# Routed tiles taken from both ends of their list, scale stores moved to ScalarE and two tiles ahead, seven x slots, and earlier weight splits in a mixture-of-experts layer

## What was changed

- `X_RING` is 7 in place of 5, and only block 7 is loaded into a slot used before.
- The raw weights of group 0 are loaded after x block 2 in place of after x block 0. Groups 1, 2 and 3 are split and stored earlier, and raw group 3 is loaded before the table is read. ScalarE and VectorE still begin with the split of group 0.
- Counters of the split stores are one for each slot and half.
- The scale store is issued by ScalarE, and scales are transposed three tiles ahead of their use in place of two; the DRAM ring of scales has four places in place of three. SyncE waits for the store only ahead of the first scale load of a tile.
- Rows and scales (`load_rows`, `load_sid`) are loaded by separate functions, the scales a tile earlier.
- The table's constants give the tiles as 0, 18, 1, 17, ..., 9; since tiles alternate between the weight slots, slot 0 holds tiles from the front of the list and slot 1 those from its back.

```diff
--- before.py
+++ after.py
@@ -21,9 +21,10 @@
 UNIT = 2 * BANK
 SHARED_CHUNKS = SHARED // P
 SHARED_UNITS = BLOCKS * 2
-X_RING = 5
+X_RING = 7
 XC_RING = 4
 SID_RING = 8
+S_RING = 4
 
 
 BATCHES = BLOCKS // 2
@@ -79,7 +80,7 @@
     cond_dram = nc.dram_tensor("cond_dram", (B, C, C), f32).ap()
     rows_dram = nc.dram_tensor("rows_dram", (ROWS, ROW), f32).ap()
     w_dram = nc.dram_tensor("w_dram", (GROUPS, P, PAIRS, 2, 2, 2 * P), f32).ap()
-    s_dram = nc.dram_tensor("s_dram", (3, GROUP_SIZE, BANK), f32).ap()
+    s_dram = nc.dram_tensor("s_dram", (S_RING, GROUP_SIZE, BANK), f32).ap()
 
     with ExitStack() as ctx:
         def sb(name, shape, dt=f32):
@@ -181,7 +182,7 @@
         cond_stored = sems("cond_stored", 2)
         cond_loaded = sems("cond_loaded", 2)
         shared_stored = sems("shared_stored", X_RING)
-        w_stored = sem("w_stored")
+        w_stored = [sems(f"w_stored{slot}_", 2) for slot in range(2)]
         dummy_stored = sem("dummy_stored")
         out_zeroed = sem("out_zeroed")
         pads_stored = sem("pads_stored")
@@ -189,7 +190,7 @@
         rows_loaded = sems("rows_loaded", 2)
         sid_loaded = sems("sid_loaded", SID_RING)
         w_loaded = [sems(f"w_loaded{slot}_", PAIRS) for slot in range(2)]
-        s_stored = sem("s_stored")
+        s_stored = sems("s_stored", S_RING)
         scale_loaded = sems("scale_loaded", PAIRS)
         out_added = sem("out_added")
 
@@ -273,7 +274,6 @@
 
             sp.dma_start(raw_rest, rest_w).then_inc(rest_loaded, DMA)
             load_x(0)
-            load_raw(0)
             half = B // 2
             sp.wait_ge(cond_gathered, DMA)
             for h in range(2):
@@ -292,8 +292,9 @@
                 if h == 0:
                     sp.dma_start(raw_up, up_w).then_inc(up_loaded, DMA)
                     sp.dma_start(raw_down, down_w).then_inc(down_loaded, DMA)
-            for b in range(2, X_RING):
-                load_x(b)
+            load_x(2)
+            load_raw(0)
+            load_x(3)
             sp.dma_start(bias_sb[:, :], gate_b.rearrange("(a e) -> a e", a=1).to_broadcast([P, EXPERTS]))\
                 .then_inc(bias_loaded, DMA)
             sp.dma_start(ids_sb[:, :], ids).then_inc(consts_loaded, DMA)
@@ -304,6 +305,9 @@
             sp.dma_start(out[TOKENS:TOKENS + BANK, 0:ROW], pad_rows).then_inc(out_zeroed, DMA)
             sp.dma_start(out[TOKENS:TOKENS + BANK, ROW:H], pad_rows[:, 0:H - ROW]).then_inc(out_zeroed, DMA)
 
+            for b in range(4, X_RING):
+                load_x(b)
+
             def store_shared(b):
                 sp.wait_ge(shared_added, b + 1)
                 sp.dma_start(out_rows[:, BT * b:BT * (b + 1), :], x_in[:, b % X_RING, :, :])\
@@ -313,7 +317,7 @@
                 for w in range(2):
                     sp.wait_ge(w_hi, 2 * g + w + 1)
                     sp.wait_ge(w_lo, 2 * g + w + 1)
-                    sp.dma_start(w_dram[g, :, :, w], w_ring[:, g % 2, :, w].bitcast(f32)).then_inc(w_stored, DMA)
+                    sp.dma_start(w_dram[g, :, :, w], w_ring[:, g % 2, :, w].bitcast(f32)).then_inc(w_stored[g % 2][w], DMA)
 
             def next_x(b):
                 sp.wait_ge(shared_stored[b % X_RING], DMA)
@@ -324,12 +328,12 @@
             store_shared(0)
             next_x(0)
             store_shared(1)
-            next_x(1)
             store_split(1)
             load_raw(2)
             store_shared(2)
-            next_x(2)
             store_shared(3)
+            store_split(2)
+            load_raw(3)
 
             row_of, group_of, col_of, need_of = [], [], [], []
 
@@ -344,6 +348,8 @@
                     sp.wait_ge(x_transposed, i - 1)
                 src = rows_dram[bass.ds(row_of[i], BANK), 0:LAT].rearrange("(p j) l -> p j l", j=BT)
                 sp.dma_start(rows_sb[:, i % 2, :, :], src).then_inc(rows_loaded[i % 2], DMA)
+
+            def load_sid(i):
                 if i >= SID_RING:
 
                     sp.wait_ge(out_added, (i - SID_RING + 1) * BT * DMA)
@@ -362,70 +368,58 @@
                 src = w_dram[bass.ds(group_of[i], 1), :, u].rearrange("a p w h c -> (a p) w h c")
                 sp.dma_start(w_ring[:, i % 2, u].bitcast(f32), src, cond=need_of[i]).then_inc(w_loaded[i % 2][u], DMA)
 
-            def store_s(i):
-                sp.wait_ge(s_t_copied, i + 1)
-                sp.dma_start(s_dram[i % 3], s_t[0:GROUP_SIZE, i % 2, :]).then_inc(s_stored, DMA)
-
             def load_scale(i, u):
                 if i > 0:
                     sp.wait_ge(scaled_ready, PAIRS * (i - 1) + u + 1)
-                src = s_dram[i % 3, 2 * u:2 * u + 2, :].rearrange("e t -> (e t)").rearrange("(a n) -> a n", a=1)
+                if u == 0:
+                    sp.wait_ge(s_stored[i % S_RING], (i // S_RING + 1) * DMA)
+                src = s_dram[i % S_RING, 2 * u:2 * u + 2, :].rearrange("e t -> (e t)").rearrange("(a n) -> a n", a=1)
                 sp.dma_start(scale_ring[:, u, :], src.to_broadcast([P, UNIT])).then_inc(scale_loaded[u], DMA)
 
             store_shared(4)
+            store_split(3)
             sp.wait_ge(table_ready, 1)
             for g in range(GROUPS):
                 pad = sp.value_load(table[0:1, T_PAD + g:T_PAD + g + 1], min_val=g * REGION,
                                     max_val=g * REGION + TOKENS)
                 sp.dma_start(rows_dram[bass.ds(pad, BANK), :], pad_rows).then_inc(pads_stored, DMA)
-            store_split(2)
-            load_raw(3)
-            store_shared(5)
-            for i in range(3):
+            for i in range(4):
                 read_table(i)
             for i in range(2):
                 read_group(i)
-            store_split(3)
-            sp.wait_ge(w_stored, 2 * GROUPS * DMA)
+            for slot in range(2):
+                for w in range(2):
+                    sp.wait_ge(w_stored[slot][w], GROUPS // 2 * DMA)
             for u in range(PAIRS):
                 for i in range(2):
                     load_weights(i, u)
-            store_shared(6)
+            store_shared(5)
             sp.wait_ge(pads_stored, GROUPS * DMA)
             sp.wait_ge(dummy_stored, DMA)
             sp.wait_ge(rows_scattered, scatters(BATCHES - 1))
             for i in range(2):
+                load_sid(i)
                 load_rows(i)
+            for i in range(2, 4):
+                load_sid(i)
+            store_shared(6)
             store_shared(7)
-            store_s(0)
-            sp.wait_ge(s_stored, DMA)
+            load_rows(2)
             for u in range(PAIRS):
                 load_scale(0, u)
-            load_rows(2)
             for i in range(X_TILES):
-                more = i + 1 < X_TILES
-                if more:
-                    store_s(i + 1)
-                    sp.wait_ge(s_stored, (i + 2) * DMA)
-                    load_scale(i + 1, 0)
-                    if i > 0:
-                        read_group(i + 1)
-                        load_weights(i + 1, 0)
-                    load_scale(i + 1, 1)
-                    if i > 0:
-                        load_weights(i + 1, 1)
-                if i + 3 < X_TILES:
-                    read_table(i + 3)
-                if more:
-                    load_scale(i + 1, 2)
-                    if i > 0:
-                        load_weights(i + 1, 2)
-                if i + 3 < X_TILES:
-                    load_rows(i + 3)
-                if more:
-                    load_scale(i + 1, 3)
-                    if i > 0:
-                        load_weights(i + 1, 3)
+                for u in range(PAIRS):
+                    if u == 3 and i + 4 < X_TILES:
+                        read_table(i + 4)
+                        load_sid(i + 4)
+                    if u == 3 and i + 3 < X_TILES:
+                        load_rows(i + 3)
+                    if i + 1 < X_TILES:
+                        if u == 0 and i > 0:
+                            read_group(i + 1)
+                        load_scale(i + 1, u)
+                        if i > 0:
+                            load_weights(i + 1, u)
             sp.wait_ge(out_added, X_TILES * BT * DMA)
 
         @block.gpsimd
@@ -607,17 +601,18 @@
                     pe.wait_ge(scores_ready, BLOCKS)
                     pe.wait_ge(rank_read, BATCHES)
                 else:
-                    pe.wait_ge(s_t_copied, i + 1)
+                    pe.wait_ge(s_t_copied, min(i + 2, X_TILES))
                 for j in range(BT):
                     last = pe.transpose(t_banks[:, 0, j * P:(j + 1) * P], rows_sb[:, i % 2, j, :], ident[:, :])
                 last.then_inc(x_transposed, 1)
 
             def transpose_s(i):
                 pe.wait_ge(sid_loaded[i % SID_RING], (i // SID_RING + 1) * DMA)
-                pe.wait_ge(x_hi_ready, max(1, i))
-                pe.wait_ge(x_lo_ready, max(1, i))
-                if i == 1:
-                    pe.wait_ge(s_t_copied, 1)
+
+                pe.wait_ge(x_hi_ready, max(1, i - 1))
+                pe.wait_ge(x_lo_ready, max(1, i - 1))
```

(53 more changed lines are left out.)

## The program it belongs to

```python
cond = jnp.einsum('bct,bcd->bdt', x, cond_weights[itok])        # x (128, 32, 256)
x2 = cond.reshape(-1, 256)                                     # 4096 tokens
scores = sigmoid(x2 @ gate_w.T)                                # 32 experts in 4 groups
sb = scores + gate_bias
# best 2 of 4 groups by the sum of each group's two largest sb, then the 8 largest sb inside them
wsel = scores[topi] / scores[topi].sum() * 2.5                 # cw: zero for experts not chosen
x_lat = x2 @ fc1_w.T                                           # 128 values per token
h = relu(x_lat @ w1[e].T) ** 2 * cw[:, e]                      # per expert, 128 wide
routed = (sum over e of h @ w2[e]) @ fc2_w.T
shared = relu(x2 @ shared_up_w.T) ** 2 @ shared_down_w.T       # 512 wide
out = x + shared + routed
```

## The kernel as it stood

| | before |
|---|---|
| time, median of 3 (lowest to highest) | 529.13 us (527.48 to 531.74) |
| the profiled execution's own time | 535.87 us |
| its span | 534.1 us |
| TensorE matmul busy (PE) | 437.9 us, 82% |
| TensorE weight load busy (PEld) | 373.8 us, 70% |
| VectorE busy (DVE) | 308.7 us, 58% |
| ScalarE busy (ACT) | 283.3 us, 53% |
| GpSimd busy (POOL) | 197.6 us, 37% |
| mean granted TensorE clock | 0.894 |

### One profiled run, no edit

One profiled execution on the slowest core, in us unless ns is written; L12 is line 12 of the kernel. 1 busy time (PEld: TensorE's weight loads), 2 busy tenths in 40 slices (PEclk: granted clock), 3 DMA queues, 4 the chain that ended last, 5 costly groups with the idle time before them and its releaser, 6 DMA issues.

```text
span 534.1 us, 7101 instructions
## 1 busy us (share of the span) xinstructions
PE 437.9 (82%) x2340; PEld 373.8 (70%) x2340; DVE 308.7 (58%) x494; ACT 283.3 (53%) x343; POOL 197.6 (37%) x158
## 2 busy tenths in 40 slices
PE   8699897966999823279999879999799769999960
PEld 8689797856888733157888768888578658888840
DVE  2159474572579230148777657788647556777830
ACT  3144262642456150047777657777747565777730
POOL 4000563700564700000544334344544234444554
PEclk9789697996999957599999989999979888999985
DMA  5990313281212938677888998989999998997543
GB/s 199 252 347 15 111 57 105 70 276 47 85 58 92 339 135 295 233 227 248 211 184 219 306 305 256 229 222 253 264 267 246 312 223 242 219 232 196 133 56 40
DMA packets 69974, 104.20 MB, mean 195 GB/s; under 512 B 20425, under 2 KB 49610, under 8 KB 69346
## 3 DMA queue, kind: packets, MB, share of 16 engines
q1 hardware_dynamic: 55778, 87.88, 50.1%
q0 software_dynamic: 14160, 15.87, 18.1%
HBM read 98.04 MB, written 30.96 MB: 242 GB/s over the span
## 4 chain that ended last, share of the span: by engine, by line
PE 52%; DMA 21%; DVE 10%; ACT 6%; issue 5%; SPq 4%; POOL 1%; POOLq 0%; DVEq 0%; ACTq 0%
PE h_banks L637 17%; PE y_banks L658 15%; DMA w_ring<-w_dram 6%; PE t_banks L541 5%; PE h_banks L579 5%; DMA s_dram<-s_t 4%; PE t_banks L676 3%; DMA res<-in_experts_raw 2%; PE h_banks L519 2%; DVE act_lo L931 2%; DMA rows_sb<-rows_dram 2%; PE t_banks L622 2%; PE y_banks L597 2%; DMA out_x<-x_in 2%; DMA rows_sb<-in_cond_w,cond_sb 1%
## 5 line engine op out<-in xcount | busy, mean ns | idle before, releaser
L488 POOL DMA_INDIRECT out_x<-res,sid_sb x76 | 124.2, 1634 | 216.0 <-DMA out_x<-res,sid_sb 105.1
L1142 DVE SCALAR_TENSOR_TENSOR scaled<-h_banks,cond_bd 128x1024 f32<-128x1024 f32 x76 | 92.9, 1222 | 75.2 <-PE h_banks L637 67.5
L931 DVE TENSOR_TENSOR act_lo<-act_full,act_hi 128x1024 fp32r<-128x1024 f32 x92 | 112.4, 1221 | 40.1 <-ACT act_full L791 29.6
L637 PE MATMUL h_banks<-xc_hi,w_ring 128*128 128x512 f32 x304 | 103.2, 422 | 20.6 <-DMA w_ring<-w_dram 15.6
L467 POOL DMA_INDIRECT rows_dram<-payload,slot_idx x64 | 66.6, 1041 | 90.8 <-DVE payload L1065 72.5
L658 PE MATMUL y_banks<-act_hi,w_ring 128*128 128x512 f32 x304 | 84.7, 401 | 0.0
L812 ACT ACTIVATE act_hi<-scaled 128x1024 fp32r<-128x1024 f32 x76 | 79.9, 1052 | 7.3 <-DVE scaled L1142 6.4
L814 ACT ACTIVATE act_full<-scaled 128x1024 f32<-128x1024 f32 x76 | 79.8, 1049 | 0.0
L637 PEld LDWEIGHTS h_banks<-xc_hi,w_ring 128*128 128x128 f32 x304 | 54.0, 196 | 32.6 <-issue 24.2
L658 PEld LDWEIGHTS y_banks<-act_hi,w_ring 128*128 128x128 f32 x304 | 59.1, 195 | 13.4 <-ACT act_hi L812 0.3
L637 PE MATMUL h_banks<-xc_lo,w_ring 128*128 128x512 f32 x152 | 61.6, 405 | 0.0
(11 more groups left out here) (131 smaller groups left out, 710.1 us busy)
## 6 DMA issues: line engine op xcount, KB each, us to landing
w_ring<-w_dram SPq DMA_DIRECT2D x76, 512.0 KB
cond_bd<-s_dram SPq DMA_DIRECT2D x76, 512.0 KB, 5.5
w_dram<-w_ring SPq DMA_DIRECT2D x8, 1024.0 KB, 6.8
rows_sb<-rows_dram SPq DMA_DIRECT2D x19, 256.0 KB, 6.3
x_in<-in_x SPq DMA_DIRECT2D x8, 512.0 KB, 4.9
res<-in_experts_raw SPq DMA_DIRECT2D x4, 1024.0 KB, 10.2
out_x<-x_in SPq DMA_DIRECT2D x8, 512.0 KB, 3.1
rows_dram<-in_pad_rows SPq DMA_DIRECT2D x5, 328.0 KB, 4.4
```

Source lines behind the costliest of these rows:

```text
L488: pool.indirect_dma_start(out, bass.IndirectOffsetOnAxis(ap=sid_sb[:, i % SID_RING, j, GROUP_SIZE:PER_GROUP], axis=0), res[:, i % 2, j * H ...
L637: last = pe.matmul(h_banks[:, s, m * BANK:(m + 1) * BANK], w, v, start=n == 0, stop=n == 2)
L931: dve.tensor_tensor(act_lo[:, s, :], act_full[:, s, :], act_hi[:, s, :].bitcast(f32), ALU.subtract).then_inc(act_lo_ready, 1)
L1142: dve.scalar_tensor_tensor(scaled[:, u % 2, :], h_banks[:, slot_of["e", n], :], 0.0, scale_ring[:, u, :], ALU.max, ALU.mult).then_inc(scal ...
```

## Forecast, written ahead of the run

TensorE, working in one order and stopped in four places, was taken to bound the kernel. Slots 9.9, splits 7 + 13 and routed stage 15, less 8 for the late load, gave 37 us: 529 to 492 us, range 476 to 508.

## Measured

The edit saved 7.5% of the run time.

| | before | after |
|---|---|---|
| median | 531.59 us (10 runs, 527.48 to 536.65) | 491.79 us (10 runs, 489.67 to 497.58) |
| ratio, with its 95% interval | | 0.9249 (0.9213 to 0.9284) |
| span of the profiled execution | 534.1 us | 489.0 us |
| PE busy | 437.9 us, 82% | 425.2 us, 87% |
| mean granted TensorE clock | 0.894 | 0.925 |

The change made the kernel 7.5% faster. The profiled execution of before was one of its slower ones (535.87 us against the median of 531.59), so the spans differ by more, 45.1 us, than the medians do, 39.8 us.

What follows compares the result with a forecast made beforehand.

Steps and rivals of the forecast that it cites:

- taking tiles from both ends halves the reloads: Routed stage: group changes reload weights about three times from both ends, against about six in list order.
- my term of 15: Routed stage: 15 us back, two thirds of 15.6 us of expert-weight waits and some 5 us of slow matmuls.
- slow matmuls: Routed stage: the TensorE clock fell after reload stalls, six matmuls taking 2.90 us and more; some 5 us back.
- the whole 9.9 us wait for x block 7: TensorE's wait for x: seven slots remove all 9.9 us, block 7 using the slot block 0 leaves early.
- ScalarE's stall on the last raw load: Shared network: splitting weights earlier takes the stall out of its end, counted as 7 of 10.8 us.
- weight loads standing ahead of the first rows: First routed rows: splits stored before the table is read clear these loads away, 13 of 16.8 us back.
- The worry that the last raw load would now stall VectorE in mid-stage: Late fourth raw load holds VectorE, losing all 30 us before the routed stage; near 537 us, slower 0.03.
- The late first raw load: Start: group 0 load issued near 20 us, first projection waits until about 30 us, costing 8 us on the path.

## Looking back

### Why the prediction was right

Forecast: 492 us, 476 to 508. Measured: 491.79 us. The direction and the mechanisms were right; that the sum came out within 1 us is luck, because its terms erred in both directions.

**The main cause of the gain.** The kernel took 39.8 us less, 491.79 against 531.59 us, and most of it comes from the routed stage, where reloads of expert weights no longer leave late. TensorE waited 15.6 us for them in five waits before and never after, and the up matmuls of the 19 tiles spread over 254.1 us in place of 279.6. With the order of the tiles and the path of the scales both taken back in the changed kernel, and nothing else, it took 526.61 us, 34.8 more, and was no faster than the kernel before beside it (526.43). In what comes before that stage, early splits of the weights are worth 17.0 us and two more x slots 7.5 us by the medians (up to 12 by the ratios), less 12.7 us that a late first raw load costs; each is the difference that one edit of the changed kernel made.

**The routed stage: right mechanism, wrong share, too small a size.** I held that taking tiles from both ends halves the reloads, mentioned the store of the scales beside it, and counted 15 us. The reloads went from six to two, not to three, and two parts of the change each cover nearly the same loss. With list order put back alone, the kernel took 492.31 us and the stage 254.0 us, though all four reloads were back. With the order alone in the kernel before, it took 511.57 us, 18.4 us less than before beside it, and the stage 259.6 us. With neither of the two in the changed kernel it took 526.61 us, and the stage 286.5 us. So in the changed kernel it is the path of the scales that saves the stage, and the order on top of it saves 8.39 MB of traffic and no time.

The reason is SyncE's single order of issue: it used to wait for ScalarE's copy of a tile's scales, store them and wait for that store before it issued the next loads. During a reload that 16 KB store landed late: in the kernel before, SyncE's longest wait for one was 5.8 us, and in the kernel with neither part 7.2 us, while one with no reload ahead of it landed in 2.13 us:

```profile
285.83 2.13 DMA s_dram<-s_t
...
373.67 6.21 DMA s_dram<-s_t
```

The next weight loads left late and bunched. Now ScalarE stores two tiles ahead. SyncE's waits for stores fell from 50.8 us to 2.2 us, and its 45.5 us of waits for the copy are gone; instead it is early, and waits 120.3 us for scale slots to come free:

```profile
SPq L373 <- DMA s_dram<-s_t: 50.8, 19, 5.8
SPq L367 <- ACT s_t L827: 45.5, 18, 4.1
```
```profile
SPq L377 <- DVE scaled L1146: 120.3, 56, 3.6
...
SPq L377 <- DMA s_dram<-s_t: 2.2, 1, 2.2
```

The stage's gain, 25.5 us in the two traces, is 10 us over my term of 15. The part mis-sized is TensorE's idle time: I took 10 us of it away, and it fell by 18.2 (from 21.4 to 3.2 us of the stage); for slow matmuls I had 5 us, and TensorE was busy 6.8 us less. I had summed named waits, in part, and not compared the whole stage with 19 undisturbed tiles. How much of the path's gain is the earlier copy and how much is who issues the store was not separated.

On the same point the Trainium skill, page "DMA: Bandwidth & Descriptors", section "Issuing engines are not separate DMA queues", says that issuing from several engines saves only the sequencer's time of starting a transfer, which is usually small. What went away here is not the start, 0.35 us in the row of a store by SyncE, but the waits around it, up to 5.8 us at a time for a landing, in an engine that issues nearly all loads. The same page's "Rules for kernel authors" advise to issue early and wait late, and the traces agree: 50.8 us of waits became 2.2.

**Seven x slots: right, roughly.** The forecast took away the whole 9.9 us wait for x block 7. With five slots put back, the kernel took 499.30 us, 7.5 us more by the medians and about 12 by the ratios to the kernel before, and the first up matmul came 9.8 us later. TensorE's wait for x itself came back at only 3.9 us; where the rest of the cost sits was not shown.

**Earlier splits: right, 20 us forecast against 17.0.** I counted 7 us for ScalarE's stall on the last raw load and 13 us for weight loads standing ahead of the first rows. With the splits put back alone the kernel took 508.83 us; TensorE's wait for the rows went from 7.2 us to 17.6, and that in the shared down matmuls from 6.4 to 16.6. The worry that the last raw load would now stall VectorE in mid-stage came to 3.7 us of ScalarE's time. The 7.2 us that are left for the first rows are a wait on the last scatter: SyncE waits 4.6 us for it and only then issues the loads.

**The late first raw load: right mechanism, too small a size.** The forecast was 8 us. ScalarE still rounds group 0 first, so it idled 21.00 us, and TensorE waited 9.4 us for the first projection. With the load put back right behind the first x block the kernel took 479.08 us, so the cost is 12.7 us. I had put the first rounding at about 30 us, 8 us later than before, and counted nothing behind it. That delay was only 5.0 us, but by the first relu it had become 10.6, because after its idle time TensorE ran 48 latent matmuls at a granted clock of 0.50 in 11.5 us, where the kernel with the early load took 6.7 us for them at 1.00. The page "TensorE: Matmul & The Clock Gate" of the Trainium skill, section "What's actually happening", says that half clock is the default state and activity lifts it; the trace agrees, with 0.60 of the clock from 20 to 35 us, when TensorE was busy for 5.56 of 15 us.

**The sum.** Forecast 9.9 + 20 + 15 - 8 = 37 us. Measured, in the same terms: 7.5 to 10 us for the slots, 17 for the splits and 25 for the stage (this one from the two traces, not from a run), less 12.7, which is 37 to 39, against 39.8 by the medians. A routed stage that I had 10 us too small and a late load that I had 5 us too cheap, with 3 us too much for the splits, came out nearly even. The parts do not simply add, though: with the routed stage's two parts taken back the kernel lost 34.8 us and not 25, and of the 12 us or so that the other parts are worth one by one, nothing clear of noise was left over the kernel before. About 7 us of that is a routed stage longer than before, 286.5 against 279.6 us, with nine waits for weights in place of five; why is open. Single counters for each slot of the split stores and the new place of `root_of_weights` in ScalarE's order were not undone alone.

### What to carry to other kernels

A small store whose landing is waited for by the engine that issues all loads puts each load behind it late; copy and store a stage earlier, from another engine, and wait only ahead of the first read. Two remedies for one stall don't add up: undo each alone, and both, before saying which one helped (here 492.31, 511.57 and 526.61 us). When a load is moved behind others, look at what its first consumer holds up in the engine's order: here the move cost 12.7 us, and the kernel with that load put back is the fastest measured, 479.08 us. Moving the consumer instead was not run.

### What was not expected of the hardware

- A delay early in the kernel doubled by way of the clock: 5.0 us of late rounding became 10.6 us at the first relu, 4.8 of them in 48 matmuls at a granted clock of 0.50 in place of 1.00. It was not made up later: 10.5 us at the first up matmul of the routed stage, and 11.7 us in the span (12.7 by the medians).
- Reloads of expert weights at up to 350 GB/s (DMA share 1.08) in stretches of 25 us slowed TensorE by nothing that the rows show, 24.80 us busy of 25, so long as the loads left in time.
- The same code up to the routed stage reached its first up matmul at 226.6 us in one profiled execution (granted clock 0.80 between 50 and 100 us) and at 217.1 us in another (0.93). Two traces of the changed kernel's code up to there reached it at 205.5 and 209.1 us. A difference of some 9 us ahead of that point, between two single traces, need not come from the code.
